# A sample-innermost copy of the packed sums ahead of the second weight's product

## The edit

After each load of a chunk's sums, VectorE copies it in four pieces (17, 17, 17 and 16 values of g) into a new tile `s_cols` [120, 67, 128 samples], and TensorE reads the left operand from there, contiguous in the sample. A piece's copy waits until TensorE is done with that piece of the chunk before; TensorE waits for each piece's copy. The load of chunks 2 and 3 waits for the copy of the chunk two before, not for its product. The tile `h2` becomes a second name of `z0_t`.

```diff
+    n_pieces = (GP + PIECE - 1) // PIECE
...
+        s_cols = sb("s_cols", [R1, GP, P])
...
-        h2 = sb("h2", [P, n2, B])
+        h2 = z0_t
...
             for c in range(2, CH):
-                sp.wait_ge(z1_ps, c - 1)
+                sp.wait_ge(s_turned, (c - 1) * n_pieces)
                 if c == CH - 1:
                     sp.wait_ge(s_out, CH * STEPS * SOUT + 1)
                 sp.dma_start(s_rows[c % 2][:], scr_s[c]).then_inc(srow_in[c % 2], 16)
...
             pe.sem_inc(z1t_ps, 1)
+            pe.sem_inc(piece_done, n_pieces)
...
                     c = pair * 2 + i
-                    pe.wait_ge(srow_in[i], pair * 16 + 16)
                     pe.wait_ge(z1_sb, c + 1)
                     for g in range(GP):
                         if g % PIECE == 0:
                             pe.wait_ge(cw1_in[g // PIECE], 16)
-                        mm = nc.tensor.matmul(ps_z1[:, 0:J], s_rows[i][:, :, g], cw1_pieces[g // PIECE][:, g % PIECE, :],
+                            pe.wait_ge(s_turned, c * n_pieces + (g // PIECE + 1))
+                        mm = nc.tensor.matmul(ps_z1[:, 0:J], s_cols[:, g, :], cw1_pieces[g // PIECE][:, g % PIECE, :],
                                               start=(g == 0), stop=(g == GP - 1))
-                    mm.then_inc(z1_ps, 1)
+                        if g % PIECE == PIECE - 1 or g == GP - 1:
+                            mm.then_inc(piece_done, 1)
+                    pe.wait_ge(piece_done, c * n_pieces + 2 * n_pieces)
+                    pe.sem_inc(z1_ps, 1)
                     turn(c)
...
+        @block.vector
+        def _(dve):
+            with dve.Fori(0, CH // 2) as pair:
+                for i in range(2):
+                    c = pair * 2 + i
+                    dve.wait_ge(srow_in[i], pair * 16 + 16)
+                    for n in range(n_pieces):
+                        g0, g1 = n * PIECE, min(GP, n * PIECE + PIECE)
+                        dve.wait_ge(piece_done, c * n_pieces + (n + 1))
+                        nc.vector.tensor_copy(s_cols[:, g0:g1, :], s_rows[i][:, :, g0:g1].rearrange("p b g -> p g b")
+                                              ).then_inc(s_turned, 1)
```

More of the change, by code:

```diff
@@ L949, in dense_layers @@
         weights_in = sem("weights_in")
+        s_turned = sem("s_turned")
+        piece_done = sem("piece_done")
         z1_ps = sem("z1_ps")
```

## What the kernel has to compute

```
for wq, wk, wv, cw in two layers:                       # K = 32, F = 40, J = 200
    phi   = einsum('bfk,bgk->bkfg', x0 * wk, res * wq)
    alpha = softmax(phi, axis=f)
    x     = (alpha * x0 * wv).reshape(B, K, F*G)        # [b, k, f*g]
    res   = einsum('bkc,cj->bjk', x, cw)                # [b, 200, k]
z = concat(res_layer0, res_layer1).sum(axis=k)          # [512, 400]
h = concat(z, dense)                                    # [512, 416]
y = relu(relu(h @ W1 + b1) @ W2 + b2) @ W3
```

## Baseline

| | before |
|---|---|
| three runs, us | 3009.81, 3011.14, 3015.05 |
| profiled execution's own time, us | 3012.49 |
| its span in the trace, us | 3010.8 |
| mean granted TensorE clock, share of full | 0.988 |
| TensorE busy over the span | 94% |
| VectorE busy over the span | 70% |
| stretch of the second weight's product (L1013), us from the span's start | 2838.7 to 2981.5 |

### Profiler output for the unedited kernel

The page is one execution under the profiler, slowest core; times in us unless marked ns, Lnnn a source line. Parts: engine busy times, 40 slices in busy tenths (PEclk is TensorE's granted clock), DMA queues, the critical chain, the costliest instruction groups (busy, mean ns, idle before and its releaser), DMA issues. The chain is left out here.

```text
span 3010.8 us, 93960 instructions
## 1 busy us (share of the span) xinstructions
PE 2828.7 (94%) x34268; PEld 2031.2 (67%) x34268; DVE 2094.7 (70%) x1563; ACT 1648.5 (55%) x3734; POOL 1879.0 (62%) x1489
## 2 busy tenths in 40 slices
PE   0399999999999999999999999999999999999799
PEld 0367777777676777776676777676666777776597
DVE  3477788777787778776787787776787787776300
ACT  0256666666565666665566666665666666665200
POOL 5796655666986666565996656655996656654000
PEclk9899999999999999999999999999999999999899
DMA  3433223322332223322342223322242223322870
GB/s 116 109 78 69 58 72 72 70 67 60 76 75 65 66 61 79 72 58 63 73 80 61 66 68 71 76 56 65 69 80 61 65 70 71 75 62 58 183 168 0
DMA packets 592171, 223.06 MB, mean 74 GB/s; under 512 B 568128, under 2 KB 588688, under 8 KB 590529
## 3 DMA queue, kind: packets, MB, share of 16 engines
q1 hardware_dynamic: 585313, 215.72, 31.3%
q0 software_dynamic: 6560, 3.39, 0.9%
HBM read 137.85 MB, written 91.63 MB: 76 GB/s over the span
## 5 line engine op out<-in xcount | busy, mean ns | idle before, releaser
L648 ACT ACTIVATE ex<-ps_phi 128x400 f32<-128x400 f32 x2560 | 1126.1, 506 | 540.6 <-PE ps_phi L748 531.5
L591 DVE TENSOR_TENSOR ex<-ex,ps_r 128x2000 f32<-128x2000 f32 x512 | 1121.7, 2232 | 200.5 <-PE ps_r L772 200.5
L487 POOL TENSOR_TENSOR reused<-reused 128x1600 f32<-128x1600 f32 x128 | 465.3, 3635 | 598.9 <-DVE reused L610 598.3
L825 PE MATMUL ps_o<-reused,xt 128*128 128x200 f32 (+1 forms) x3328 | 691.7, 343 | 0.0
L748 PE MATMUL ps_phi<-t_rows,reused 128*128 128x200 bf16 x5120 | 648.6, 255 | 8.2 <-DMA t_rows<-scr_t 4.3
L759 PE MATMUL ps_z<-ex,zsel 128*32 128x200 f32 x10240 | 651.9, 345 | 0.0
L748 PEld LDWEIGHTS ps_phi<-t_rows,reused 128*128 128x128 bf16 x5120 | 456.2, 122 | 189.7 <-issue 119.8
L825 PEld LDWEIGHTS ps_o<-reused,xt 128*128 128x128 f32 (+1 forms) x3328 | 541.3, 191 | 34.6 <-issue 30.6
L598 DVE RECIPROCAL rz<-ps_z 128x200 f32<-128x200 f32 x128 | 180.2, 1408 | 390.7 <-PE ps_z L759 390.7
L790 PE MATMUL ps_s<-ex,vst 128*32 128x200 f32 x8192 | 444.9, 335 | 5.4 <-ACT s_st L671 3.1
L814 PE MATMUL ps_phi<-ident,reused 128*128 128x128 f32 (+1 forms) x1664 | 299.0, 294 | 142.9 <-POOL reused L487 133.2
(11 more groups left out here) (71 smaller groups left out, 1730.5 us busy)
## 6 DMA issues: line engine op xcount, KB each, us to landing
t_rows<-scr_t SPq DMA_DIRECT2D x128, 400.0 KB, 3.4
reused<-scr_d SPq DMA_DIRECT2D x512, 80.0 KB
scr_t<-t_split SPq DMA_DIRECT2D x256, 150.0 KB
scr_s<-s_st SPq DMA_DIRECT2D x512, 25.1 KB
scr_t<-t_split SPq DMA_DIRECT2D x128, 100.0 KB
scr_d<-in_blank SPq DMA_DIRECT2D x2, 5140.0 KB, 19.9
scr_d<-a_split SPq DMA_DIRECT2D x432, 20.0 KB
scr_s<-s_st SPq DMA_DIRECT2D x512, 6.3 KB
```

What stands on the lines that cost most here:

```text
L487: nc.gpsimd.tensor_tensor(x[:], x[:], v0[:, at(a)].to_broadcast([P, F, F]), ALU.mult).then_inc(x_ready, 1)
L591: nc.vector.tensor_tensor(e, e, ps_r[r % 2][:, 0:2 * G].unsqueeze(1).to_broadcast([P, FG, 2 * G]), ALU.mult).then_inc(norm_done, 1)
L648: nc.scalar.activation(ex[par][:, j, 2 * qh:2 * qh + 2, :].rearrange("p q g -> p (q g)"), slot("p", p)[:, 0:2 * G], ACT.Exp).then_inc(ex_r ...
L825: mm = nc.tensor.matmul(ps_o[:, 0:J], xt[0:w, g, i * P:i * P + P], cw0_sb[0:w, ct, :], start=(ct == 0), stop=(ct == CT - 1))
```

## A guess before measuring

Once TensorE's pitch falls, transfers of the sums bind: of 41 us saved, 21 to 22 reach the end, including 1 to 2 us lost to a reduced clock, giving 2990.5 us, range 2982 to 3004 (8 in 10).

## On the chip

The edit saved 0.6% of the run time.

| | before | after |
|---|---|---|
| median of the timed runs, us | 3010.47 (3009.64 to 3015.05) | 2992.81 (2990.82 to 2997.09) |
| ratio after to before | | 0.994, 95% interval 0.9923 to 0.9957 |
| profiled execution's own time, us | 3012.49 | 2990.82 |
| its span, us | 3010.8 | 2989.1 |
| product's stretch: first load of `cw1` issued to last copy out of PSUM, us | 2838.04 to 2981.58 = 143.5 | 2835.12 to 2959.91 = 124.8 |

The change makes the kernel faster by 17.7 us in the median. The two profiled spans differ by 21.7 us, but 2.9 of those lie ahead of the product, in the main loop, which the change does not touch: the product's first load was issued anywhere from 2835.1 to 2842.5 us in the traces of this study. The stretch is therefore the better measure of what the change did: 18.8 us less.

What follows compares the result with a forecast made beforehand.

Steps and rivals of the forecast that it cites:

- The pitch: Product after the main loop: contiguous weight loads cut the matmul pitch from 249 to 164-180 ns, 41 us in all.
- the other half: Product: transfers then bind, chunk 1's sums and chunk 2's load come no sooner, so only 21 to 22 us reach the end.
- Mis-sized: the copy: VectorE's first piece of chunk 2, 2176 elements between landing and product: about 2.4 us.
- the clock: TensorE in the product: a reduced clock after idle time adds about 1 to 2 us.
- the landing: Chunk 2's load: issued at 2885.8, 23.1 us to landing, there at 2909.
- the forecast gain: Whole kernel: 21 to 22 us less, with the network behind the product unchanged.
- Chunk 3's earlier load: Queued right after chunk 2's, lands near 2931, copy ready near 2934, chunk 3 ends near 2958.
- The way to slower: Product: pitch stays 249 ns and both queued loads land near 2929, giving 3028 us; slower given 0.04.
- The feared case: Loads of chunks 2 and 3 share engines, both land near 2929; alone, gain only 3 to 5 us, 3007.

## Review

### Why the prediction was right

In what follows a chunk is a quarter of the 512 samples, whose sums come in one load of 4 MB, and the stretch runs from the issue of the product's first load of `cw1` to the last copy of its results out of PSUM: 143.5 us before, 124.8 after.

**The main cause.** TensorE read its left operand with a step of 67 elements. Its weight loads took 346 ns each, and the product's 536 matmuls came every 249 ns. From the contiguous copy a weight load takes 190 ns and the pitch is 172 ns. With the contiguous read alone, no copy and no changed wait, the kernel took 2988.45 us against 3010.62 before, and had the same 172 ns: the step set the pitch. That it did so through the weight load is read from the durations, since the right operand was the same in both. The Trainium skill states, in the page "SBUF — State Buffer", section "Door 1: The DMA port swizzle", that SBUF has lines of 16 bytes, that accesses which stay in one line go at full bandwidth, and that each one that crosses to a new line pays a penalty; this case's weight loads agree, 346 against 190 ns with steps of 268 and 4 bytes. No run here varied the step to find where the penalty begins.

**The pitch.** The prediction took the strided weight load as the cause, on the strength of a contiguous product of the main loop, whose rows it read as a pitch of 164 to 180 ns. The measured pitch is 172 ns, and 536 x 77 ns is 41 us, as it said.

**Where the other half went.** It said that only some 21 to 22 of those 41 us would reach the end, because chunk 1's sums would land no sooner and chunk 2's load would still be issued behind a queue of other transfers. Measured from the stretch's start, chunk 1's product began at 40.6 us before and its copy at 40.3 after; chunk 2's load was issued at 47.7 before and 47.3 after. The stretch fell by 18.8 us. How much the transfers took is shown by both kernels with the loads of chunks 1 to 3 cut to an eighth (3005.26 and 2969.06 us): the change was then worth 35.6 us of the stretch. The kernel before lost 6.0 us to these waits, the kernel after 22.8, which is 16.8 of the 22.5 us between 41.3 and 18.8. The other 5.7 are the change's own and lie in chunk 0: with short loads its product began 4.4 us into the stretch instead of 0.7, behind the first copy, and its first 68 matmuls took 3.0 us more than those of a chunk at the full clock (14.73 against 11.70 us, granted clock 0.79), where before it was 0.9 (17.92 against 17.01 us, granted clock 0.90).

**Mis-sized: the copy.** The prediction gave the first piece 2.4 us, by the 2232 ns of a contiguous two-input operation on 2000 elements. It took 3.9 us, and it stands between landing and product for chunk 2. With each 17-wide copy split into 16 and 1 values of g (2989.78 us) the first piece took 2.2 us, and the product ended 3.0 us sooner in the stretch, of which 1.7 by the piece itself. Altogether the copy costs 4.3 us of the stretch, by the run with the contiguous read and without the copy.

**Mis-sized: the clock and the landing.** It allowed 1 to 2 us for a reduced clock after idle time. The first 68 matmuls of chunk 2 took 14.14 us, those of chunk 3, with no wait ahead, 11.69: 2.45 us. Chunk 2's load took 24.4 us to land where the prediction used the 23.1 from before. With the copy's 1.5 us these make 3.3 to 4.3 us; the stretch fell by 2.2 to 3.2 us less than the 21 to 22 forecast. Of the difference 0.5 is that chunk 2's load was also issued 0.5 us sooner in the stretch, and the rest is rounding in the forecast's times. Why the load took 1.3 us longer is open: it took 24.5 us also with chunk 3's load held back, and 23.5 without the copy.

**Some luck in the time.** The forecast time, 2990.5 us, missed the median by 2.3 us, but the forecast gain missed by 3.8. The prediction took its 21 to 22 us from about 3012 us, the time of the profiled execution (3012.49), and not from the median of 3010.47. That the miss in the time is the smaller one is luck.

**Chunk 3's earlier load.** The prediction counted on this load being queued right behind chunk 2's and landing near 2931, 93 us into the stretch. It was issued 6.7 us behind, when the last copy of chunk 1 was done, and landed near 2927, 92 us into its stretch. But with the load put back behind the product, issued 14.8 us later, it landed at the same time, and the kernel took 2992.28 us, the same as with it. TensorE's faster pitch already released the buffer in time. This step was superfluous, not wrong in its sum.

**The way to slower.** The feared case was two loads that share the engines and both land late. It did not come. Issued 6.7 us apart, the second took 37.8 us to land, but the first took 24.4 us, against 24.5 with the second held back; and with the two issued 1.0 us apart, in the kernel with split copies, the first took 24.1 us. They landed one behind the other, 20.1 us apart.

### What to carry to other kernels

Compare the weight load's duration with that of another product in the same trace that has the same columns: 346 against 191 ns in the kernel before was the case for the change, and a run that reads the wrong values contiguously prices the remedy without building it. Then ask what the product waits for once it is fast. Here the sums arrive by a schedule of transfers that a faster product does not hurry, and issuing the loads of chunks 2 and 3 ahead of the network's weights and the first layer's small stores was worth a further 7.6 us of the stretch (2985.94 us). When a copy on VectorE stands between a landing and its use, try 16 rows as well as 17: 2.0 against 3.9 us here.

### What the runs showed of the hardware

- **A copy of 16 rows and one of 17.** A strided float32 copy from SBUF to SBUF on VectorE took 3.9 us for 17 rows of 128 and 2.0 us for 16: 1.8 and 1.0 ns per element. All 16-wide copies of the split kernel took about 2.0 us. The Trainium skill ("VectorE: DVE Perf Modes", section "Mode 2×_2P") says that a copy uses both read ports when the outermost dimensions of source and destination are even, or odd and equal. The two durations agree with that if the destination, a contiguous piece, counts as one row of 2176 and so not as 17; no run here tested a destination of 17 separate rows, nor another even or odd number, so a limit between 2048 and 2176 elements would explain the two durations as well.
- **Even the fast copy is slow.** The 16-wide copy takes about as long per element as the contiguous two-input operation of the main loop (1.0 against 1.1 ns). By that section of the Trainium skill it should move two at a time. The step of 67 elements in its source is the likely reason, but no run here copied without a step.
- **Issue can be held for long.** In the changed kernel SyncE needed 14.6 us to issue the two bias loads and 13.45 us for one of 32 KB while large transfers were in flight; with the sums' loads cut short 8.3 and 1.7 us. The load of 32 KB brings the dense features, and the network's first layer began only 95 us after its issue had ended: a small transfer that is not wanted yet holds back a large one that is.
- **Loads in one queue land one behind the other.** A load of 4020 KB took 23 to 24.5 us from issue to landing when no other such load was under way ahead of it; one issued behind another landed 20 to 21 us after it.
- **TensorE's clock falls in the transfer waits and returns during the work.** The stretches of 10 us in the kernel after have, as columns, the window, its length, busy time of PE, PEld, DVE, ACT and POOL with counts, granted clock, transfer share and GB/s:

```profile
2860.00:2870.00 10.00, 5.01 (x30) 4.44 (x28) 0.00 (x0) 0.75 (x3) 0.00 (x0) 0.89 0.93 194
2870.00:2880.00 10.00, 0.61 (x2) 0.61 (x3) 4.55 (x2) 0.00 (x0) 0.00 (x0) 0.50 0.67 160
2880.00:2890.00 10.00, 10.00 (x46) 10.00 (x45) 9.02 (x3) 0.00 (x0) 0.00 (x0) 0.75 0.87 195
2890.00:2900.00 10.00, 10.00 (x61) 10.00 (x61) 0.00 (x0) 0.00 (x0) 0.00 (x0) 1.00 0.98 206
```

  During the wait the granted clock is 0.50, the 1.2 GHz level; 46 matmuls fit in the 10 us after it, 61 in the next 10 at 2.4 GHz.
